# A graph kernel of four layers: the first hop's table built right behind the first layer, with the edge decoding and the walk laid out behind it

### What does this kernel compute?

```python
x = _layernorm(x + gin(x, src, dst), axis=-1)
x = _layernorm(x + attention(x, relation_emb, W, src, dst, edge_type), axis=-1)
x = _layernorm(x + gat_gru(x, ...), axis=-1)
x = _layernorm(x + cheb(x, ...), axis=-1)

# attention, two hops over the edges (head = src, tail = dst)
res, ent = x, x
for _ in range(2):
    a_input = concatenate([ent[head], ent[tail]], axis=-1)
    e = leaky_relu(sum(a_input @ W * relation_emb[edge_type], axis=-1), 0.2)
    ex = exp(e - segment_max(e, head)[head])
    alpha = ex / segment_sum(ex, head)[head]
    ent = l2_normalize(segment_sum(ent[tail] * alpha[:, None], head) + ent)
    res = 0.5 * res + ent
```

### What does the change do?

The relation weights are loaded, turned and multiplied in a new function that is called just before the first layer's norm, where all engines also wait for the adjacency's store to have ended. The score weights are then filled at the opening of the attention layer, and the first hop's table follows with no barrier in between. VectorE decodes the edges behind the table's rows; the walk, its constants and the source rows are laid out behind the table, before the hop's batches. The engines' parts of the hop wait for the decoded tails or for the laid walk, each for what it needs. The scratch of all this lies in the end of the ring's room, so GpSimd waits for the laid walk before it fetches into that end (18 of the ring's 44 groups). Cut to its core:

```diff
@@ layer_gin @@
-def layer_gin(k, sb, cst, psum, A, x, given):
+def layer_gin(k, sb, cst, psum, A, x, given, beside_norm):
...
     k.meet("dve act pe sp")
+    beside_norm()
     k.V(k.dve.tensor_tensor(res[:, :, :], res[:, :, :], b_all[:, P:P + D].unsqueeze(1).to_broadcast([P, NB, D]), ALU.add))
     layer_norm(k, res[:, :, :], x[:, :, :], scrap, cst.stat, D)
-    k.meet("dve act pe sp")
-
@@ sorted_edges @@
+def sorted_edges(k, cst, keep, scratch, S):
...
     dve.tensor_copy(values[:, :, :], S.sorted[:, :, :])
     dve.wait_ge(bases.sem, bases.at())
     V(dve.tensor_copy(base[:, :], S.base[:, :]))
-    dve.memset(S.src_f[:, NT:TP], float(NPAD))
-    dve.memset(S.typ_f[:, NT:TP], 0.0)
-    dve.memset(S.first_a[:, NT:TP], float(NB))
-    dve.tensor_scalar(S.dst_i[:, 0:NT], values[:, 0, :], float(NPAD // 2), None, ALU.add)
-    V(dve.tensor_scalar(tmp_i[:, 0, 0:NT], values[:, 1, :], LO, None, ALU.add))
-    V(dve.tensor_scalar(tmp_i[:, 1, 0:NT], tmp_i[:, 0, 0:NT], NREL - 1, None, ALU.bitwise_and))
-    dve.tensor_copy(S.typ_f[:, 0:NT], tmp_i[:, 1, 0:NT])
-    V(dve.tensor_scalar(tmp_i[:, 0, 0:NT], tmp_i[:, 0, 0:NT], 5, None, ALU.logical_shift_right))
-    V(dve.tensor_copy(S.src_f[:, 0:NT], tmp_i[:, 0, 0:NT]))
-    V(dve.scalar_tensor_tensor(S.src_f[:, 0:NT], base[:, :], float(P), S.src_f[:, 0:NT], ALU.mult, ALU.add))
-    dve.tensor_copy(S.first_a[:, 0:NT], base[:, :])
-    V(dve.tensor_scalar(tmp[:, :], cst.pcol[:, :], float(LAST), float(NPAD), ALU.is_ge, ALU.mult))
-    V(dve.tensor_tensor(S.src_f[:, NT - 1:NT], S.src_f[:, NT - 1:NT], tmp[:, :], ALU.max))
-
-
-def hop_tables(k, carve, scratch_at, cst, psum, dram, scores_w, own_parts, h_in):
+
+    def decode_dve(dve):
+        dve.memset(S.src_f[:, NT:TP], float(NPAD))
+        dve.memset(S.typ_f[:, NT:TP], 0.0)
+        dve.memset(S.first_a[:, NT:TP], float(NB))
+        S.decoded = V.mark(dve.tensor_scalar(S.dst_i[:, 0:NT], values[:, 0, :], float(NPAD // 2), None, ALU.add))
+        V(dve.tensor_scalar(tmp_i[:, 0, 0:NT], values[:, 1, :], LO, None, ALU.add))
+        V(dve.tensor_scalar(tmp_i[:, 1, 0:NT], tmp_i[:, 0, 0:NT], NREL - 1, None, ALU.bitwise_and))
+        dve.tensor_copy(S.typ_f[:, 0:NT], tmp_i[:, 1, 0:NT])
+        V(dve.tensor_scalar(tmp_i[:, 0, 0:NT], tmp_i[:, 0, 0:NT], 5, None, ALU.logical_shift_right))
+        V(dve.tensor_copy(S.src_f[:, 0:NT], tmp_i[:, 0, 0:NT]))
+        V(dve.scalar_tensor_tensor(S.src_f[:, 0:NT], base[:, :], float(P), S.src_f[:, 0:NT], ALU.mult, ALU.add))
+        dve.tensor_copy(S.first_a[:, 0:NT], base[:, :])
+        V(dve.tensor_scalar(tmp[:, :], cst.pcol[:, :], float(LAST), float(NPAD), ALU.is_ge, ALU.mult))
+        V(dve.tensor_tensor(S.src_f[:, NT - 1:NT], S.src_f[:, NT - 1:NT], tmp[:, :], ALU.max))
+
+    return decode_dve
@@ hop_tables, on_dve @@
             dve.tensor_copy(rows[:, f:f + n, D + 1:ROW], scores(i)[:, :, 1, :]).then_inc(filled.sem, 1)
+        behind_rows(dve)
         for m in range(2):
             dve.wait_ge(parted.sem, parted.at(m))
@@ hop_edges @@
     def on_pool(pool):
+        pool.wait_ge(k.V.sem, S.decoded)
         for g in range(NG):
             burst = g // SB
+            if hop == 0 and g == RG - ROOM_GROUPS:
+                pool.wait_ge(k.V.sem, S.laid)
+                pool.wait_ge(S.rows_out.sem, S.rows_out.at(1))
...
     def on_sp(sp):
+        sp.wait_ge(k.V.sem, S.laid)
+        sp.wait_ge(S.rows_out.sem, S.rows_out.at(1))
...
     def on_pe(pe):
+        pe.wait_ge(k.V.sem, S.laid)
...
     def on_act(act):
+        act.wait_ge(k.V.sem, S.laid)
@@ attention_hop @@
-    k.meet("pe dve act pool sp")
-    hop_tables(k, carver(arena, at), carver(arena, rest), cst, psum, dram, scores_w, own_parts, h_in)
+    if hop == 1:
+        k.meet("pe dve act pool sp")
+    hop_tables(k, carver(arena, at), carver(arena, rest), cst, psum, dram, scores_w, own_parts, h_in, behind_rows)
+    lay_walk()
@@ layer_attention, parts of it now relation_scores @@
-def layer_attention(k, cst, psum, dram, arena, x, S, keep):
+def relation_scores(k, cst, psum, dram, arena, S):
...
     spilled = k.sig("adjacency_spilled", 16)
-    for e in (sp, dve, act, k.pool, pe):
+    for e in (k.sp, k.dve, k.act, k.pool, k.pe):
         e.wait_ge(spilled.sem, spilled.at())
-    k.meet("pe dve act pool sp")
-    sorted_edges(k, cst, keep, carver(arena, region), S)
-    S.walk = schedule(k, keep, keep, cst, psum, S.first_a, TG, BSTEPS, "_b")
-
-    S.slots = keep("walk_slots", [1, S.walk.shape[2]], I32)
-    S.due = keep("walk_due", [1, 2, S.walk.shape[2]], I32)
-    S.step_src = keep("step_src", [P, BSTEPS, TG], BF16)
-    S.step_typ = keep("step_typ", [P, BSTEPS, TG], BF16)
-    S.step_count = keep("step_count", [P, BSTEPS], F32)
-    S.largest, S.ceiling = keep("largest", [P, BSTEPS + 1], F32), keep("largest_ceiling", [P, BSTEPS], F32)
-    scores_w = keep("scores_w", [P, 4 * NREL], F32)
-    first = carver(arena, region)
-    w_in, rel_in = first("w_in", [D, 2, D], F32), first("rel_in", [NREL, D], F32)
-    w_t, rel_t = first("w_t", [D, 2, 2, D], F32), first("rel_t", [D, NREL], F32)
-    S.walk_f, S.slots_f, S.lap = [first(n, [1, S.walk.shape[2]], F32) for n in ("walk_groups", "walk_slots_f", "walk_lap")]
-    ent = keep("ent", [P, NB, D], F32)[:, :, :]
-    cst.minus_block = keep("minus_block", [P, NB], F32)
-    cst.iota_st = keep("iota_st", [P, P, TG], BF16)
-    cst.iota_rel = keep("iota_rel", [P, TG, NREL], BF16)
-    cst.block_lane = keep("block_lane", [P, NB], F32)
-    src_t = first("source_rows", [P, 7, P], F16)
-    block_of, goes_on = first("step_block", [1, BSTEPS], F32), first("block_goes_on", [1, BSTEPS], F32)
-    onward, onward_spread = k.sig("block_goes_on"), k.sig("goes_on_spread")
-    rows_turned, rows_cast, rows_out = k.sig("source_rows_turned"), k.sig("source_rows_cast"), k.sig("source_rows_out", 16)
-    whole = TP // P
+    S.scratch = carver(arena, ROOM_AT)
+    w_in, rel_in = S.scratch("w_in", [D, 2, D], F32), S.scratch("rel_in", [NREL, D], F32)
+    w_t, rel_t = S.scratch("w_t", [D, 2, 2, D], F32), S.scratch("rel_t", [D, NREL], F32)
     relation_in, turned, copied, made = k.sig("weights_in", 16), k.sig("nodes_turned"), k.sig("nodes_copied"), k.sig("nodes_made")
-    k.dve.memset(scores_w[:, :], 0.0)
-    k.meet("pe dve act pool sp")
 
     def on_sp(sp):
         sp.dma_start(w_in, dram["L1_gnn_W"].rearrange("(m i) j -> i m j", m=2)).then_inc(relation_in.sem, 16)
         sp.dma_start(rel_in, dram["L1_gnn_relation_emb"]).then_inc(relation_in.sem, 16)
-        sp.wait_ge(rows_cast.sem, rows_cast.at())
-        sp.dma_start(dram["src_rows"][0:whole * P].rearrange("(c p) q -> p c q", p=P), src_t[:, 0:whole, :]).then_inc(rows_out.sem, 16)
-        sp.dma_start(dram["src_rows"][whole * P:TP], src_t[0:TP - whole * P, whole, :]).then_inc(rows_out.sem, 16)
 
     def on_pe(pe):
         pe.wait_ge(relation_in.sem, relation_in.at(1))
         for m in range(2):
             pe.transpose(psum[m][0:D, 0:D], w_in[:, m, :], cst.ident[0:D, 0:D])
         pe.transpose(psum[2][0:D, 0:NREL], rel_in, cst.ident[0:NREL, 0:NREL]).then_inc(turned.sem, 1)
-        pe.wait_ge(onward.sem, onward.at())
-        pe.matmul(psum[7][:, 0:BSTEPS], cst.ones[0:1, :], goes_on[0:1, :], start=True, stop=True).then_inc(onward_spread.sem, 1)
-        for c in range(whole + 1):
-            n = min(P, TP - c * P)
-            ins = pe.transpose(psum[5 + c // 4][0:n, c % 4 * P:(c % 4 + 1) * P], S.src_f[:, c * P:c * P + n], cst.ident[:, :])
-        ins.then_inc(rows_turned.sem, 1)
         pe.wait_ge(copied.sem, copied.at())
         for m in range(2):
-            ins = pe.matmul(psum[3 + m][:, 0:NREL], w_t[:, m, :, :].rearrange("p n d -> p (n d)"), rel_t, start=True, stop=True)
+            ins = pe.matmul(psum[6 + m][:, 0:NREL], w_t[:, m, :, :].rearrange("p n d -> p (n d)"), rel_t, start=True, stop=True)
         ins.then_inc(made.sem, 1)
 
     def on_act(act):
@@ -1440,10 +1425,67 @@
             act.activation(w_t[:, m, :, :], psum[m][0:D, 0:D].unsqueeze(1).to_broadcast([D, 2, D]), ACT.Copy)
         act.activation(rel_t, psum[2][0:D, 0:NREL], ACT.Copy).then_inc(copied.sem, 1)
         act.wait_ge(made.sem, made.at())
+
+    on_sp(k.sp)
+    on_pe(k.pe)
+    on_act(k.act)
+    for e in (k.dve, k.act, k.sp, k.pool):
+        e.wait_ge(relation_in.sem, relation_in.at(1))
+    relation_in.close(2)
...
+def layer_attention(k, cst, psum, dram, arena, x, S, keep):
+
+    region = (HELD * NPAD)
+    scratch = S.scratch
+    decode_dve = sorted_edges(k, cst, keep, scratch, S)
+    scores_w = keep("scores_w", [P, 4 * NREL], F32)
+    cleared = k.V.mark(k.dve.memset(scores_w[:, :], 0.0))
+
+    def scores_act(act):
+        act.wait_ge(k.V.sem, cleared)
         for m in range(2):
             for n in range(2):
                 half = slice(n * D, (n + 1) * D)
-                act.activation(scores_w[half, (2 * n + m) * NREL:(2 * n + m + 1) * NREL], psum[3 + m][half, 0:NREL], ACT.Copy)
```

(130 more changed lines are left out.)

### What does the profiler show before the change?

One profiled execution on the slowest core, in us unless ns is written; L12 is line 12 of the kernel. 1 busy time (PEld: TensorE's weight loads), 2 busy tenths in 40 slices (PEclk: granted clock), 3 DMA queues, 4 the chain that ended last, 5 costly groups with the idle time before them and its releaser, 6 DMA issues. The chain is left out here.

```text
span 4536.9 us, 62983 instructions
## 1 busy us (share of the span) xinstructions
PE 3036.0 (67%) x16260; PEld 2263.2 (50%) x16261; DVE 3267.3 (72%) x7768; ACT 2103.4 (46%) x5566; POOL 1772.9 (39%) x1694
## 2 busy tenths in 40 slices
PE   5888888887355555555435555555555888779878
PEld 2444444466245545555435555555545888435534
DVE  8888888843577777777667888888858886444345
ACT  4555555551344444444344555555526886132231
POOL 0000000061577777777277777777710000021110
PEclk7999999988555555555555555555555555789988
DMA  0000000030322222222122222222240000000000
GB/s 21 0 0 0 0 0 0 0 160 1 71 66 66 66 66 66 66 66 66 32 69 65 66 66 67 67 66 66 65 166 1 1 1 2 11 4 1 4 9 8
DMA packets 136549, 183.49 MB, mean 40 GB/s; under 512 B 48763, under 2 KB 110116, under 8 KB 135396
## 3 DMA queue, kind: packets, MB, share of 16 engines
q0 software_dynamic: 50048, 77.77, 7.7%
q1 hardware_dynamic: 85348, 84.60, 6.9%
q10 hardware_dynamic: 896, 18.10, 0.9%
HBM read 158.02 MB, written 22.33 MB: 40 GB/s over the span
## 5 line engine op out<-in xcount | busy, mean ns | idle before, releaser
L1121 POOL DMA_INDIRECT adjacency<-dram_table,sorted_dst x1564 | 1597.8, 1022 | 668.8 <-issue 426.1
L1148 PE MATMUL bank<-adjacency 128*128 x3520 | 779.4, 419 | 468.9 <-ACT adjacency L1180 468.9
L1148 PEld LDWEIGHTS bank<-adjacency 128*128 128x128 f32 x3520 | 759.2, 332 | 510.7 <-issue 510.7
L1193 ACT ACTIVATE adjacency<-adjacency 128x128 f32<-128x128 bf16 x1760 | 536.8, 395 | 49.4 <-DVE adjacency L1245 49.3
L1901 PE MATMUL bank<-adjacency,cheb_parts 128*128 128x512 f16 (+1 forms) x2100 | 437.1, 367 | 52.2 <-ACTq L97 31.4
L664 ACT ACTIVATE adjacency<-bank 128x400 f32 x590 | 296.9, 503 | 318.6 <-PE bank L636 313.3
L1173 PE MATMUL bank<-ident,adjacency 128*128 128x128 f32 x440 | 117.7, 420 | 476.2 <-DVE adjacency L1302 476.2
L2170 POOL TENSOR_TENSOR cheb_y<-cheb_y,cheb_gain 128x512 f32<-128x512 f32 (+1 forms) x21 | 24.2, 1150 | 980.4 <-DVE cheb_y L2086 980.4
L1180 ACT ACTIVATE adjacency<-adjacency 128x2048 f32<-128x2048 f32 x110 | 210.3, 1912 | 408.9 <-DVE adjacency L1220 408.9
L633 PE MATMUL bank<-cell_hot,src_hot 128*128 128x400 f16 x1180 | 319.7, 353 | 74.0 <-DVE cell_hot L571 73.0
L730 POOL IOTA base_room<- 128x782 int32 x1 | 0.8, 781 | 934.9 <-ACTq L97 934.9
(11 more groups left out here) (491 smaller groups left out, 6274.4 us busy)
## 6 DMA issues: line engine op xcount, KB each, us to landing
adjacency<-dram_src_rows SPq DMA_DIRECT2D x440, 128.0 KB, 3.0
adjacency<-dram_table,sorted_dst POOLq DMA_INDIRECT x1564, 2.5
dram_adjacency<-adjacency ACTq DMA_DIRECT2D x1, 17600.0 KB, 46.3
adjacency<-dram_adjacency SPq DMA_DIRECT2D x1, 15387.5 KB, 39.4
dram_table<-adjacency SPq DMA_DIRECT2D x8, 291.0 KB, 6.2
adjacency<-dram_adjacency SPq DMA_DIRECT2D x1, 2212.5 KB, 14.5
dram_nodes<-x_nodes SPq DMA_DIRECT2D x1, 800.0 KB, 3.3
x_nodes<-dram_nodes SPq DMA_DIRECT2D x1, 800.0 KB, 5.8
```

Source lines behind the costliest of these rows:

```text
L1121: pool.indirect_dma_start(ring[:, j % (RG * TG), :], None, dram["table"], bass.IndirectOffsetOnAxis(ap=S.dst_i[:, j:j + 1], axis=0)).then_ ...
L1148: ins = pe.matmul(sums[b % 2][:, s * W1:(s + 1) * W1], reach[:, b % 3, s, t, :], ring[:, bass.ds(at_r[s], TG), :][:, t, 0:W1], start=(t == ...
L1193: ins = act.activation(reach[:, b % 3, s, t, :], hot[:, b % 2, s, :, t], ACT.Identity, scale=-FAR, bias=score[:, b % 2, s * TG + t:s * TG ...
```

### What were the times without the change?

| what | us |
| --- | --- |
| time, median of 3 | 4540.35 |
| profiled execution | 4538.48 |
| its span | 4536.9 |
| busy: TensorE, VectorE, ScalarE, GpSimd | 3036.0, 3267.3, 2103.4, 1772.9 |
| indirect fetches (L1121), 1564 in both hops, mean of one | 1.022 |
| idle of GpSimd before them | 668.8, of it 426.1 "issue" |
| fetch of a source row (440 of 128 KB), issue to landing | 3.0 |
| store of a table piece (8 shown as a group, 291 KB), issue to landing | 6.2 |

### Faster or slower?

Faster: a run takes 0.53% less time than it did.

The changed kernel takes 4518.66 us (median of 5, 4516.42 to 4522.48) against 4540.35 us: 21.7 us less, ratio 0.9947 with a 95% interval of 0.9936 to 0.9958. Its profiled execution has a span of 4520.7 us.

A forecast was written before the change was run, and what follows sets the result against it. The prediction took the first hop to be bound by GpSimd's 782 fetches: with the table at about 1119 us, the first fetch comes at about 1137 instead of 1159, and the hop ends 22 us earlier, for 4518 us, range 4511 to 4527.

The forecast's parts named there:

- The work taken out from between norm and table: Between the norm's end and the first hop's table: the table was to start at about 1119 us instead of 1141.00.
- 1.3 us for the score weights: Before TensorE may go on: four small ScalarE copies of the score weights, estimated to cost 1.3 us more.
- The price in the norm: At the first layer's norm: VectorE waits for the relation weights, about 3 us, by a source row fetch's 3.0 us to landing.
- The first fetch: At the first hop's start: first indirect fetch at about 1137 us instead of 1159, 22 us earlier.
- the 18.25 us from the opening copy to the fetch: From the copy that opens the first hop's table to the first indirect fetch: 18.25 us, as in the kernel before.
- The start of the batches: First hop: edge batches start hardly earlier, some 20 us behind what the fetches allow, and catch up after about eight of 55.
- after eight batches: First hop: the batches' lag of some 20 us was to be caught up after about eight of 55 batches.
- The 2.9 us of spare time a batch: VectorE in the first hop: 49.4 us idle for arrivals within 17 batches, read as 2.9 us of spare time each.
- What could hold GpSimd back: First hop: a full ring could stall GpSimd, for some 4543 us; the wait for the laid walk was expected to be harmless.
- the ring of 44 groups: Strongest way to the other side: late batches fill the ring, GpSimd stalls, the 22 us return with the norm's 3: some 4543.
- the wait for the laid walk after 104 fetches: GpSimd's wait after 26 groups, over 100 us into the first hop, when the walk was to have long been laid.
- The sum: Whole kernel: the first hop ends with its fetches, about 22 us earlier, and nothing later changes; 4518 us.

### Why was the prediction right, and what it missed?

The main cause of the 21.7 us is that the first hop's indirect fetches start 24.6 us earlier, at 1134.63 instead of 1159.25 us, and that a hop lasts as long as its 782 fetches, which GpSimd issues with 0.3 us and no other pause between them. With the fetches alone held back again until the walk was laid, by 16.0 us, the kernel took 4536.95 us against 4520.17 without that (the changed kernel with one more register operation a batch, which all the experiments had), and its ratio to the kernel before was 0.9997 (0.9988 to 1.0007), although decoding and walk stayed where the change puts them.

- **The work taken out from between norm and table.** The prediction had the copy that opens the table at 1119 us by the sum of its rows, counting in it 1.3 us for the score weights that are spent behind that copy. It started at 1117.35, the sum without that term, and the table's first filled rows came at 1120.44 instead of 1143.07, 22.6 us earlier. This step was right; the 1.3 us belong to the stretch behind the copy.
- **The price in the norm.** About 3 us were predicted for VectorE's wait on the relation weights; it was 3.02 us. The 3 us stood for the landing of one fetch; in the trace the second of the two loads is issued 1.0 us into the wait and lands 2.0 us later, so that the size is right and its parts met by luck. With that wait put behind the norm the first fetch came 3.5 us earlier and the median was 4516.98 us against 4520.17.
- **The first fetch.** Predicted at 1137, it was 1134.63. The term that was off is the 18.25 us from the opening copy to the fetch, taken over from before: it was 17.28 us, although the score weights' copies now lie in it (1.0 us more up to the first filled rows, and 0.7 us more for filling the rest). What shrank is the end: from the last filled row to the first fetch there were 9.48 us before and 6.77 us after, since the table's last store landed 5.7 us behind its issue instead of 8.6. In the kernel before, fetches of source rows, 128 KB each, were issued right behind that store, from 1151.46 on; in the changed kernel they wait for the walk and begin at 1152.33, when GpSimd has long been fetching. The change thus also cleared the way of that store, which the prediction did not have. No run puts these transfers back beside the store alone, so their part is suggested by the traces and not shown.
- **The start of the batches.** They were to start hardly earlier. VectorE's opening of the hop did (1152.01 instead of 1154.77), but its first pick of arrived rows came 14 us earlier, at 1167.33 instead of 1181.38, because before it had stood idle for 12.55 us for the fetches there. The lag behind the fetches thus grew by 10.6 us at the first pick and not by some 20, and was caught up sooner than after eight batches: VectorE's first idle time for arrivals, 1.6 us, shows before the fourth pick, at 1216 us. This was a smaller error, on the safe side. The 2.9 us of spare time a batch were read too high: the 49.4 us of idle time in 17 batches hold the 12.55 us before the first pick, and without them 2.3 us a batch are left.
- **What could hold GpSimd back.** The prediction named the ring of 44 groups, and the wait for the laid walk after 104 fetches, as the places where the gain could return. Neither is the first bound. GpSimd starts a burst of 16 fetches only when TensorE's lookups of source scores for the batch two bursts back are done, so it can issue 32 fetches before batch 0's lookups. In the changed kernel these ended at 1160.95 and the 33rd fetch started at 1176.03: 15 us of room. With the batches held back by 11.9 us the time stayed (4519.25 us); with them held back by 29 us GpSimd stood still once for 17.18 us and the kernel took 4541.77 us, as much as the whole gain; with the same delay and two bursts more of room it took 4527.49 us. This step was missed: the argument from the spare time of a batch says how fast a lag is made up, not how large it may be at its start.
- **The sum.** 22 us were predicted from the first fetch to the end. In the two profiled executions it was 24.6 us at the first fetch, 20.6 at the second hop's first fetch, 15.8 at the end of its last one and 16.2 in the span; the medians of the timed runs differ by 21.7. The changed kernel's profiled execution (4521.98 us) was 3.3 us above its median and that of the kernel before (4538.48) 1.9 us below, so the traces show a smaller gain than the medians. What is lost on the way is busy time of the fetches, 4.8 us more in the first hop (803.8 against 799.0) and 4.9 in the second (803.7 against 798.8). That it is as large in the second hop, where nothing was altered, speaks against the change as its cause. In the profiles of two other kernels that fetch in the changed order and hold nothing back it was 804.0 and 801.6 in the first hop and 800.2 and 801.8 in the second; what sets it from one execution to the next is open. So 4518 came out against 4518.66 partly by luck: a fetch 2.4 us earlier than predicted and somewhat slower fetches met.

### What carries over to other kernels?

When one engine issues the transfers that a long stage lives on, look for the earliest moment at which its first transfer could start, and move everything that only its consumers need behind that moment. Then look for the nearest wait that ties the issuing engine to its consumers, counted in transfers, and compare it with the consumers' late start; that margin, here 32 fetches where the buffer holds 176, says how much preparation may be moved at no cost.

### What did the runs show of the hardware?

The indirect fetches get slower beside some of VectorE's operations. In the kernel before 1287 of the 1564 take 0.94 to 0.96 us; about once a batch one takes 1.56 us, beside the comparison of 2048 elements that marks the sources (L1308). Timelines of GpSimd and of VectorE:

```profile
1193.96 1.56 POOL L1121 DMA_INDIRECT adjacency<-dram_table,sorted_dst  x1 [0.30 <-issue]
...
1216.31 1.56 POOL L1121 DMA_INDIRECT adjacency<-dram_table,sorted_dst  x1 [0.30 <-issue]
...
1233.12 1.56 POOL L1121 DMA_INDIRECT adjacency<-dram_table,sorted_dst  x1 [0.30 <-issue]
```

```profile
1193.49 1.22 DVE L1308 TENSOR_TENSOR adjacency<-iota_st,step_src 128x2048 bf16<-128x2048 bf16 x1
...
1215.83 1.22 DVE L1308 TENSOR_TENSOR adjacency<-iota_st,step_src 128x2048 bf16<-128x2048 bf16 x1
...
1232.64 1.22 DVE L1308 TENSOR_TENSOR adjacency<-iota_st,step_src 128x2048 bf16<-128x2048 bf16 x1
```

Each of these starts about 0.5 us into that comparison and ends about 0.8 us behind it. Over both hops 106 fetches start so, and take 1.53 us on average. It is no fixed step: 33 that start about 1.5 us ahead of the comparison, beside two operations that also read two tensors from SBUF (L1298, a maximum of 1024 elements, and L1302), take 1.74 us on average, and one took 1.95. The fetches that lie beside one of three other long operations and nothing else stay at 0.94 to 0.95 us: 125 beside a reduction with one input (L1241), 106 and 93 beside operations with one input in SBUF and one in PSUM (L1220, L1235).

The Trainium skill, "SBUF — State Buffer", section "SBUF: two separate sides", describes a port pair that VectorE and GpSimd share as a lock, which a VectorE operation with two SBUF inputs takes against a GpSimd operation that reads SBUF. The trace agrees in part: the long operations that slow a fetch read two tensors from SBUF and those that leave it alone do not, but 73 fetches that lie beside the pick (L1232) and nothing else stay at 0.94 to 0.95 us too, and it multiplies two tensors from SBUF, in pieces of 0.29 us. The same section of the Trainium skill has GpSimd locked out of writing a transfer's descriptors while VectorE runs in a mode that takes two ports; no run here tells whether it is the reading or the writing that is held up. The Trainium skill, "SBUF — State Buffer", section "A bandwidth-pool intuition that's wrong (but worth ruling out)", gives some 620 ns alone and some 3100 ns beside a VectorE copy for a transfer issued from GpSimd; here it is 0.94 and 1.56 us for the issue of one fetch, beside another operation of another length, and the measurement stands for this kernel.

It would fit with this that the first hop's fetches were busy for 809.7 and 810.2 us, against 804.0, in the two kernels where VectorE's batches had started 29 to 31 us late and then followed one another with less idle time. With the longer room for GpSimd, though, the second hop's fetches were also 5.7 us slower without any late start, so this is not shown.
